# The layers behind the recurrence of one round, placed in half steps of the next round's recurrence

## The diff under test

Layer 1 and layer 2 of a round leave the stretch between two recurrences. The 80 steps of the four rounds follow each other without a break; each step has two places (slots), one in its middle and one at its end, and tables at the head of the file say in which slot of the next round's steps each piece of layers 1, 2 and 3 stands. The side work uses three PSUM banks (A, B, C); the transposed state and the aggregation share one (TG), and the transposes out of the recurrence, the zone and the second convolution use H. The recurrence's work tiles hn, g_hi, g_lo, rh, hd and zd have one copy instead of two, and the gates are written back into their PSUM banks. The first 25 nodes of a quad are packed by a transfer into one tile of 100 partitions, normalised and turned at once. The biases of layers 1 and 3 are added by one 512-column matmul per quad in place of four 128-column ones. The part of layer 1 that was x, theta, adjacency is now x, adjacency, theta. The last round's layers 1 to 3 stand behind the last step.

```diff
+TURN_OUT, STATS1, AGGR1, NORM1, TURN1, LINEAR1, GATE1, EXP1, FINISH1 = -4, -4, -3, -2, 0, 1, 2, 3, 4
+STATS2, NORM2, TURN2, PACK_EARLY, PACK_LATE = 6, 7, 8, 11, 15
+SUPPORT = [9, 11, 12, 13, 15, 16, 17, 18, 19]
+CONV2 = [at + 3 + (at + 3) % 2 for at in SUPPORT]
+BACK, AGGR3, NORM3, TURN3, LINEAR3, AGGREGATE3, FINISH3 = 24, 25, 26, 28, 29, 30, 31
-        hn = [sb(f"hn{i}", [128, QUAD, 128]) for i in range(2)]
-        g_hi = [sb(f"g_hi{i}", [128, 512], f32r) for i in range(2)]
+        hn = sb("hn", [128, QUAD, 128])
+        g_hi, g_lo = sb("g_hi", [128, 512], f32r), sb("g_lo", [128, 512], f32r)
-        T_BANK, G_BANK, R_BANK, Z_BANK, H_BANK, I_BANK, A_BANK, B_BANK = bank
+        TG, C_BANK, R_BANK, Z_BANK, H_BANK, I_BANK, A_BANK, B_BANK = bank
...
+        def due(slot, lead, at, pace=2, units=QUADS):
+            found = []
+            for r in range(1 if lead < 0 else 0, ROUNDS):
+                u, rest = divmod(slot - SLOTS * (r + lead) - at, pace)
+                if rest == 0 and 0 <= u < units:
+                    found.append((r, u))
+            return found
...
+            def load_zone(r, q):
+                sp.wait_ge(sem["l1_out"], r * QUADS + q + 1)
+                sp.dma_start(xz[0:PACKED, q, :], x_res[0:ZONE, cols(q), :]).then_inc(sem[f"xz_loaded{q}"], 16)
...
+            def l1_linear(r, q):      # TensorE
...
+                nc.tensor.matmul(C_BANK[:], ones_r[:], bias_row(0), start=True, stop=False)
...
+            for n in range(ALL):      # TensorE: the steps
...
+                state_product(H_BANK, 2, q, True).then_inc(sem["gates_h"], 1)
+                if n:
+                    pe.wait_ge(sem["rh_ready"], n)
+                state_product(R_BANK, 0, q)
+                pe.wait_ge(sem["hb_ready"], n + 1)
+                beside(2 * n)
+                if n + 1 < ALL:
+                    turn_h(n + 1)
+                pe.wait_ge(sem["g_lo_ready"], n + 1)
+                message_product(R_BANK, 0, layer).then_inc(sem["gates_r"], 1)
+                if n:
+                    pe.wait_ge(sem["z_ready"], n)
+                state_product(Z_BANK, 1, q)
+                message_product(Z_BANK, 1, layer).then_inc(sem["gates_z"], 1)
+                if n:
+                    pe.wait_ge(sem["h_new"], n)
+                message_product(I_BANK, 2, layer, True).then_inc(sem["gates_n"], 1)
+                beside(2 * n + 1)
+                if n + 1 < ALL:
+                    aggregate(n + 1)
...
+            for n in range(ALL):      # ScalarE: the steps
+                act.wait_ge(sem["g_made"], n + 1)
+                nc.scalar.activation(g_hi[:], TG[:], ACT.Copy).then_inc(sem["g_hi_ready"], 1)
+                act.wait_ge(sem["gates_h"], n + 1)
+                nc.scalar.activation(rh[:], H_BANK[:], ACT.Identity, bias=bhh[:, 2:3]).then_inc(sem["hb_ready"], 1)
+                beside(2 * n)
+                if n + 1 < ALL:
+                    turned_h(n + 1)
...
+                beside(2 * n + 1)
+                act.wait_ge(sem["pre_ready"], n + 1)
+                nc.scalar.activation(I_BANK[:], I_BANK[:], ACT.Tanh, bias=bih[:, 2:3]).then_inc(sem["n_ready"], 1)
...
+            for n in range(ALL):      # VectorE: the steps
+                if n:
+                    difference(n - 1)
+                dve.wait_ge(sem["g_hi_ready"], n + 1)
+                nc.vector.tensor_tensor(g_lo[:], TG[:], g_hi[:].bitcast(f32), ALU.subtract).then_inc(sem["g_lo_ready"], 1)
+                if n:
+                    new_state(n - 1)
+                beside(2 * n)
+                dve.wait_ge(sem["hb_ready"], n + 1)
+                dve.wait_ge(sem["r_ready"], n + 1)
+                nc.vector.scalar_tensor_tensor(rh[:], R_BANK[:], 1.0, rh[:], ALU.add, ALU.mult).then_inc(sem["rh_ready"], 1)
+                dve.wait_ge(sem["rh_ready"], n + 1)
+                dve.wait_ge(sem["gates_n"], n + 1)
+                nc.vector.scalar_tensor_tensor(I_BANK[:], rh[:], 0.5, I_BANK[:], ALU.mult, ALU.add).then_inc(sem["pre_ready"], 1)
+                beside(2 * n + 1)
```

More of the change, by code:

```diff
@@ L41, in graph_stack @@
     NT = len(TILES)
+    FIRST_COL = [sum(RG // G for G in GROUP_GRAPHS[:g]) for g in range(NG)]
+    COL = [FIRST_COL[g] + b0 // G for g, b0, G, n in TILES]
+    SMALL = [k for k in range(NT) if TILES[k][0]]
+    NS = len(SMALL)
     ctx = ExitStack()
@@ L150, in graph_stack @@
         )}
+        for q in range(QUADS):
+            for n in ("stored", "x_res_loaded", "xz_loaded"):
+                sem[f"{n}{q}"] = ctx.enter_context(nc.semaphore(f"{n}{q}"))
         for L in range(4):
@@ L165, in per_quad, with bias_row @@
             return t[:].unsqueeze(1).to_broadcast([128, QUAD, 128])
+        def bias_row(i):
+            return bias_rows[:, i, :].unsqueeze(1).to_broadcast([128, QUAD, 128])
         def quad(t):
             return t.rearrange("p (b d) -> p b d", b=QUAD)
[L170 to L177, removed]
@@ new lines, in tile_at, with second_conv @@
+        def tile_at(slot, stage):
+            for r in range(ROUNDS):
+                at = slot - SLOTS * (r + 1) - stage
+                if at in SUPPORT:
+                    return [(r, SUPPORT.index(at))]
+            return []
+        def second_conv(slot):
+            for r in range(ROUNDS):
+                tiles = [k for k in range(NT) if CONV2[k] == slot - SLOTS * (r + 1)]
+                if tiles:
+                    return [(r, k, 128 * (1 + i)) for i, k in enumerate(tiles)]
+            return []
@@ L225, in graph_stack, with tile_in @@
+        LAST_SLOT = SLOTS * ROUNDS + FINISH3 + 2 * (QUADS - 1)
+        TAIL_STEPS = LAST_SLOT // 2 + 1 - ALL
+        def tile_in(k):
+            g, b0, G, n = TILES[k]
+            return zone[:, b0 // QUAD, 0:n] if g == 0 else packed[k][:, 0:n]
+        BLOCK_HALF = [range(0, NT // 2), range(NT // 2, NT)]
+        BLOCK_AT = {}
+        for part in BLOCK_HALF:
+            at = 0
+            for k in part:
+                BLOCK_AT[k] = at
+                at += TILES[k][3]
         N_EARLY, N_LATE = 8, 13
@@ L305, in _ @@
+            for q in range(QUADS):
+                load_zone(ROUNDS - 1, q)
+            for q in range(QUADS):
+                store_quad(ROUNDS - 1, q)
+            for q in range(QUADS):
+                sp.wait_ge(sem[f"stored{q}"], 16 * ROUNDS)
         @block.tensor
@@ L612, in _, with turn_out @@
-            every_round(pe, round_of_products)
-            middle, after = last_layer(ROUNDS)
-            for k in range(LAST_LAYER_STEPS):
-                for piece in (middle[k], after[k]):
-                    if piece:
-                        piece()
+            def turn_out(r, q):
+                pe.wait_ge(sem["h_new"], r * STEPS + STEPS - QUADS + q + 1)
+                if q:
+                    pe.wait_ge(sem["l1_x"], r * QUADS + q)
+                elif r:
+                    pe.wait_ge(sem["l2_out"], r * QUADS)
+                for j in range(QUAD):
+                    last = nc.tensor.transpose(H_BANK[:, j * 128:(j + 1) * 128], h[q][:, j * 128:(j + 1) * 128], ident[:])
+                last.then_inc(sem["l1_turned"], 1)
@@ new lines, in turn_and_sum @@
+            def turn_and_sum(r, q):
+                u = r * QUADS + q
+                pe.wait_ge(sem["ln1_xn"], u + 1)
+                if q:
+                    pe.wait_ge(sem["l1_het"], u)
+                elif r:
+                    pe.wait_ge(sem["l3_y"], u)
+                for j in range(QUAD):
+                    last = nc.tensor.transpose(A_BANK[:, j * 128:(j + 1) * 128], xn[:, q * QUAD + j, :], ident[:])
+                last.then_inc(sem["ln1_turned"], 1)
+                pe.wait_ge(sem["adjT_scaled"], u + 1)
+                if q:
+                    pe.wait_ge(sem["l1_diff"], u)
+                elif r:
+                    pe.wait_ge(sem["l3_scaled"], u)
+                for j in range(QUAD):
+                    last = nc.tensor.matmul(B_BANK[:, j * 128:(j + 1) * 128], xn[:, q * QUAD + j, :],
+                                            adjT[:, q * QUAD + j, :], start=True, stop=True)
+                last.then_inc(sem["l1_s"], 1)
@@ new lines, in turn_zone @@
+            def turn_zone(r, q):
+                pe.wait_ge(sem["ln2_xn"], r * QUADS + q + 1)
+                if q:
+                    pe.wait_ge(sem["zone_ready"], r * QUADS + q)
+                    before = [k for k in range(NT) if CONV2[k] < TURN2 + 2 * q]
+                    if before:
+                        pe.wait_ge(sem["l2_conv2_read"], r * NT + before[-1] + 1)
+                else:
+                    pe.wait_ge(sem["l1_x"], r * QUADS + QUADS)
+                pause(pe, "pe_passed")
+                nc.tensor.transpose(H_BANK[:, 0:PACKED], xz[0:PACKED, q, :], ident[0:PACKED, 0:PACKED]
+                                    ).then_inc(sem["zone_turned"], 1)
@@ new lines, in l2_hidden @@
+            def l2_hidden(r, k):
+                n = TILES[k][3]
+                pe.wait_ge(sem["l2_sup1_read"], r * NT + k + 1)
```

(170 more changed lines are left out.)

1302 lines of the change are left out of this document (570 added, 732 removed).

## The computation

```python
# layer 0: five steps of a gated recurrence
for l in range(5):
    m = h @ weight[l]; agg = A.T @ m            # A = adj != 0, per graph
    gi = agg @ w_ih.T + b_ih; gh = h @ w_hh.T + b_hh
    r, z = sigmoid(i_r + h_r), sigmoid(i_z + h_z)
    h = (1 - z) * tanh(i_n + r * h_n) + z * h
# layer 1
f_hom = (adj @ ((h @ theta) * norm)) * norm
gate = sigmoid(h @ W_t + b_t)
out = elu(gate * f_hom + (1 - gate) * (h @ W_h))
# layer 2: two graph convolutions over each of 5 groups of the first 25 nodes (the zone)
fused[idx] += softmax(fusion_w)[g] * relu(conv(relu(conv(x[idx], W1[g])), W2[g]))
# layer 3
out = relu((A_norm @ (h @ W.T + b)) * mask)
```

## The kernel as it stood

| | |
|---|---|
| time, median of 3 runs | 832.9 us |
| profiled execution, its own time | 832.89 us |
| span of its trace | 830.9 us |
| granted TensorE clock, mean | 0.938 |
| PE busy | 718.2 us (86%) |
| DVE busy | 674.9 us (81%) |
| ACT busy | 518.3 us (62%) |
| POOL busy | 327.3 us (39%) |
| DMA | 20.28 MB, mean 24 GB/s |

### Its profile

The page is one execution under the profiler, slowest core; times in us unless marked ns, Lnnn a source line. Parts: engine busy times, 40 slices in busy tenths (PEclk is TensorE's granted clock), DMA queues, the critical chain, the costliest instruction groups (busy, mean ns, idle before and its releaser), DMA issues.

```text
span 830.9 us, 12770 instructions
## 1 busy us (share of the span) xinstructions
PE 718.2 (86%) x4363; PEld 615.9 (74%) x4363; DVE 674.9 (81%) x1595; ACT 518.3 (62%) x1079; POOL 327.3 (39%) x429
## 2 busy tenths in 40 slices
PE   3799898876999999794999999885999999897666
PEld 2688666775888888583888888664888888776546
DVE  5699988894799899895779999888579889889362
ACT  5476666565568766566568766566557766556542
POOL 5123615433436433634325633633144442533530
PEclk9899999996999999996999999998799999989589
DMA  5503001000100003200100001200000000200001
GB/s 144 131 3 100 0 3 52 1 1 0 52 1 1 2 13 91 53 1 1 42 11 1 1 1 42 63 2 0 2 2 0 1 2 26 77 1 1 1 1 51
DMA packets 45816, 20.28 MB, mean 24 GB/s; under 512 B 8824, under 2 KB 45752, under 8 KB 45752
## 3 DMA queue, kind: packets, MB, share of 16 engines
q1 hardware_dynamic: 45752, 19.47, 8.9%
HBM read 15.27 MB, written 4.19 MB: 23 GB/s over the span
## 4 chain that ended last, share of the span: by engine, by line
DVE 43%; PE 40%; ACT 9%; issue 5%; POOL 2%; DMA 1%; DVEq 0%; SPq 0%
PE quad_bank L356 6%; PE quad_bank L358 6%; PE quad_bank L357 6%; DVE rh L1033 5%; DVE zd L1045 5%; DVE hd L1042 5%; PE bank L350 4%; DVE h L1047 4%; ACT gn L680 4%; DVE pre L1037 4%; DVE stats L944 3%; ACT xn L629 3%; DVE g_lo L1022 3%; PE bank L344 2%; PE quad_bank L579 2%
## 5 line engine op out<-in xcount | busy, mean ns | idle before, releaser
L856 POOL TENSOR_TENSOR h_lo<-h,h_hi 128x512 fp32r<-128x512 f32 x80 | 108.0, 1352 | 332.6 <-DVE h_hi L1018 332.6
L629 ACT ACTIVATE xn<-x_res,shift,rstd 128x128 f32<-128x128 f32 (+1 forms) x192 | 80.3, 484 | 42.2 <-POOL shift L846 41.6
L356 PE MATMUL quad_bank<-h_hi,whh_hi 128*128 128x512 f32 x240 | 104.1, 434 | 0.0
L356 PE MATMUL quad_bank<-g_hi,wc_hi 128*128 128x512 f32 x240 | 102.4, 427 | 0.9 <-DVE pre L1037 0.6
L680 ACT ACTIVATE gn<-pre,bih 128x512 f32<-128x512 f32 x80 | 57.8, 722 | 71.0 <-DVE pre L1037 70.6
L358 PE MATMUL quad_bank<-h_lo,whh_hi 128*128 128x512 f32 x240 | 96.7, 403 | 0.0
L357 PE MATMUL quad_bank<-h_hi,whh_lo 128*128 128x512 f32 x240 | 96.4, 402 | 0.0
L358 PE MATMUL quad_bank<-g_lo,wc_hi 128*128 128x512 f32 x240 | 95.2, 397 | 0.0
L357 PE MATMUL quad_bank<-g_hi,wc_lo 128*128 128x512 f32 x240 | 94.8, 395 | 0.0
L350 PEld LDWEIGHTS bank<-edge,hn 128*128 128x128 f32 x640 | 83.5, 194 | 12.7 <-DVE g_lo L1022 6.2
L350 PE MATMUL bank<-edge,hn 128*128 128x128 f32 x640 | 86.0, 278 | 5.2 <-DVE g_lo L1022 4.5
(11 more groups left out here) (153 smaller groups left out, 1744.6 us busy)
## 6 DMA issues: line engine op xcount, KB each, us to landing
x_in<-in_x SPq DMA_DIRECT2D x8, 512.0 KB, 5.4
adj_in<-in_adj SPq DMA_DIRECT2D x8, 512.0 KB, 5.1
x_res<-in_x SPq DMA_DIRECT2D x8, 512.0 KB, 5.4
out_x<-x_res SPq DMA_DIRECT2D x16, 256.0 KB, 2.3
w_sb<-in_L_gnn_W SPq DMA_DIRECT2D x1, 640.0 KB, 5.2
w_sb<-in_L_gnn_W SPq DMA_DIRECT2D x5, 128.0 KB, 4.8
rows<-in_adj SPq DMA_DIRECT2D x32, 0.6 KB
adjTI<-in_L_gnn_weight SPq DMA_DIRECT2D x1, 320.0 KB, 5.9
```

Of the source, the lines that this page charges most:

```text
L356: nc.tensor.matmul(dst[:], w_hi, m_hi, start=start, stop=False)
L629: last = nc.scalar.activation(dst[0:parts, j, :], src[0:parts, b, :], ACT.Relu, bias=shift[i][0:parts, b:b + 1], scale=rstd[i][0:parts, b: ...
L856: nc.gpsimd.tensor_tensor(h_lo[s][:], h[s][:], h_hi[s][:].bitcast(f32), ALU.subtract).then_inc(sem["h_lo_new"], 1)
```

## Measured

Change in run time: -2.9%.

The changed kernel took 808.75 us (median of 4 runs, 805.15 to 811.11); the kernel before took 832.22 us in runs beside it. The ratio is 0.9714, with a 95% interval from 0.9688 to 0.974: 23.5 us faster, where 53 us were forecast. The profiled execution took 805.15 us, its span is 803.4 us.

A forecast was written before the change was run, and what follows sets the result against it. PE was taken to need most in a loaded round (162 us, DVE about 153), neither packed fully. The sum 33 + 143 + 3 x 174 + 87 = 785 us, less some 5 for the last round, gave 780 us, range 744 to 818.

The forecast's parts named there:

- three stretches between the recurrences: Layers 1 and 2 behind a recurrence: three stretches of 58 us deleted, 174 us, their work put into steps of rounds 1 to 3.
- The first recurrence: The first round's steps, ahead of the three loaded rounds: forecast at 143 us.
- the loaded rounds: Three rounds of steps with layers 1 to 3 beside them: 174 us each (8.7 us a step), some 5 off the last.
- the end: The fourth stretch, which stays behind the last step with layer 3: 87 us, as before the change.
- What PE needs in a loaded round: PE's need in a round of steps with side work: 130 + 37 - 5 = 162 us.
- the 5 us a round for the biases: Bias matmuls, 50 us over the whole kernel, become a quarter as many, of 512 columns: 5 us a round saved.
- The moved work: PE work the steps get back from each stretch: about 44 us at clock 0.85, 37 us at full clock.
- a side piece on ScalarE stands ahead of the tanh that releases the next step: In loaded steps, one reason given why PE and DVE will not be packed fully; 174 us taken for a loaded round.
- the chain over tanh, g_hi and g_lo: In a bare step, from the n gate to the next R product: bounds it nearer 7 us than 6.03.
- The way to the other side: PE, ScalarE and VectorE wait for each other in side pieces: loaded step 10 us, total 866 us; chance of slower 0.07.

## Afterwards

### Why the prediction was right in direction and wrong in size

The prediction said that three stretches between the recurrences, 174 us, go away, that their work comes back inside the steps, and that the sum is 780 us. The kernel got faster, and 808.75 us lies inside the range of 744 to 818, but the gain is 24 us and not 53.

**The main cause of the measured outcome.** The moved stretches were no gap but mostly PE's work: PE was busy for 44 of their 58 us. This work came along into the steps, and the 14 us of idle time per stretch came back as new waits. Over the whole kernel PE's idle time is 112.7 us before and 112.4 us after, and of the 27.5 us by which the span fell 27.2 are the fall of PE's busy time from 718.2 to 691.0. That fall hangs on the biases: with the old bias matmuls put back into the new order PE was busy for 717.6 us and the kernel took 827.11 us, 18.4 us more. The new order alone was thus worth about 5 us, and the wide bias matmuls alone, in the old order, 7.4 us. There the stretches behind a recurrence got no shorter (64.5, 64.9 and 65.3 us before, 64.9, 65.9 and 64.8 with the wide matmuls, from a fixed VectorE pass in a recurrence's last step to the same pass in the next one's first step): VectorE was busy for 17.87 of 19 us in the layer 1 part of the first, and PE only idled more. Making the rows of biases on VectorE also cost 2.3 us once. Only with the stretches gone does what is saved on PE show in full.

**Where the 29 us between 780 and 808.75 lie.** The first recurrence 2, the loaded rounds 18, the end 3.4, and 5.4 that the sum had no term for: it added up pieces of the span, the time of the profiled execution is 1.8 us above its span, and that execution is the shortest of four, 3.6 us under the median.

**What PE needs in a loaded round: 162 us forecast, 166.4 and 165.3 measured in the first two.** Of its terms, the 5 us a round for the biases were right: 0.66 us in each of eight pieces. The moved work was put at 37 us, as its 44 us at a clock of 0.85 would shrink at full clock. It shrank less: with the old bias matmuls put back, a loaded round at full clock kept PE busy for 170.3 us, some 40.5 more than the 129.7 of a recurrence before. The Trainium skill, "FP8 and Floating Point Precision", section "TensorE Precision Notes", says that true FP32 takes four passes through the array. The trace agrees: four 128-column full-precision products take 0.89 us of PE from start to start, about four times the 0.234 us of one 512-column matmul of the split kind, which streams as many columns.

**The step that failed: the loaded rounds.** They were put at 174 us, 12 us of them idle, and 5 less for the last, 517 us in all; they took 184, 183 and 168, 535 us. PE idles for 17.7 us in the second, 16.1 of them in waits for ScalarE's copy of the H bank. The prediction named a part of the mechanism (a side piece on ScalarE stands ahead of the tanh that releases the next step) and sized it too small: 12 us of idle time a round where 17.7 came, and 3 to 4 us too little of busy time. What it did not name is the wait itself: PE stops in the middle of a step until ScalarE's copy has freed the H bank, even where the side piece there does not write that bank. That these waits cost time is shown: with the wait left only in the slots that write the H bank the kernel took 797.73 us, 11 us less; with half of the normalising passes left out the steps concerned lost 0.31 to 0.39 us each (the whole, in one run, 804.0 us); with layer 1's exponential, the zone's normalising pass and half of the next round's normalisation moved behind the copy the kernel took 803.6 us, and the first four steps of a loaded round lost 2.95 us together. That they can't be had by a mere exchange is shown too: with the wait restricted in the same way and that copy put ahead of the one that makes g_hi (the high half of the aggregation) the kernel took 804.75 us, 7 us more than without the exchange, and the waits for g_lo (the low half) rose by 2.9 us in the first loaded round. That run left 13.4 us of idle time in that round, the least of all; what the rest of it hangs on stays open.

The Trainium skill, "PSUM — Partial Sum Buffer", section "Engine vs sequencer instructions", says that ScalarE's queue is strictly first in, first out. The trace agrees: a product ready at about 404.5 us was copied at 407.32, behind three side passes, tanh and g_hi.

**The first recurrence: 143 us forecast, 145 measured.** Right in size, by a partly wrong way: the chain over tanh, g_hi and g_lo was put near 7 us, and a bare step took 6.40 us where it had taken 6.03; why the bare step grew was not tested. The rest of the 14 us is in steps with side work, up to 10.2 us long; in one of 9.99 us VectorE makes the rows of biases.

**The end: 87 forecast, 90.4 measured.** PE works at a mean clock of 0.84 there and waits 6.9 us for ScalarE's normalising passes of the zone and 8.3 for the other normalising passes.

**The way to the other side,** a loaded step of 10 us, did not come in the mean (9.2 us), but the steps with layer 1 are 10.7 to 11.1 us long. PE is busy for 10.9, 10.0 and 9.6 us of the first three: they hold the four products of layer 1 per quad, full-precision ones.

### What to carry to other kernels

Before work is moved from a gap into a busy stretch, subtract the bottleneck engine's busy time in the gap; only its idle time can be won, and waits in the new order may take that back. When engines have fixed orders, wait for a shared bank only where it is written (11 us here), and put the copy that frees it ahead of passes that are needed later (5 us), but not ahead of one that is needed at once (7 us lost). A saving on the bottleneck engine and a reordering should be measured apart and together: here 7 and 5 us alone made 24.

### What the runs showed of the hardware

The clock can fall within a dense recurrence, and not each time. Around the start of the fifth step of a loaded round PE idles for 0.81 and 1.87 us with three matmuls between. In one trace of the changed kernel the granted clock stayed at 1.00 behind these waits in the second loaded round, and the step took 7.79 us; in the first and the third the same instructions behind the same waits had a mean clock of 0.81 and 0.82 over the step, and it took 9.20 and 9.24 us. In the kernel with fewer normalising passes the clock was 0.50, the lower of the two levels (1.2 of 2.4 GHz), for 4 us in the second loaded round, and the step took 10.52 us. Matmuls of 512 columns start 0.43 us apart there and 0.23 us apart at the full clock. With 2.69 us of idle time, in the kernel with the passes moved behind the copy, the clock fell in all three loaded rounds.

The four executions of the changed kernel took 805.15 and 806.5 us at a mean clock of 0.97, and 811.01 and 811.11 us at 0.961 and 0.959. Only the first has a trace, so where the others lost their clock is not shown; the end behind the last step is a candidate too, at 0.84 in that trace and 0.77 to 0.79 in those of the five other kernels in the new order.

The Trainium skill, "TensorE: Matmul & The Clock Gate", section "What's actually happening", says that the clock has two levels and that recent activity of the array decides between them. By that rule a wait can cost more than its own length, as the products behind it may run at the lower level; the traces agree, with 1.4 to 2.7 us more for this step. Why one round kept its clock and two did not is told by no row here.
